# Gates of the first two routed experts spread by TensorE; the last two down products with their third token tile held back

## The chip, the cores and the metric

The program runs on 8 cores of one Trainium2 chip. Every core computes two of the sixteen batches, with the same instructions and without talking to the others. The time is device microseconds of the slowest core. TensorE (PE) multiplies matrices, VectorE (DVE), ScalarE (ACT) and GpSimd (POOL) do the rest of the arithmetic, and SyncE (SP) issues most DMAs.

## The reference, cut to what matters

A state-space kernel makes 256 tokens out of x, 128 text tokens are appended, and a self-attention block with a residual follows. Behind it stands a mixture of experts, and the change touches only that:

```python
up_s = jnp.einsum('th,seh->tse', xt, shared_up)              # 2 shared experts
shared = jnp.einsum('tse,she->th', gelu(up_s), shared_down)
probs = softmax(xt @ router_w.T)                             # 16 routed experts
topk_p, topk_i = top_k(probs, 4)
gate = zeros_like(probs).at[arange(T)[:, None], topk_i].add(topk_p)
up_r = jnp.einsum('th,reh->tre', xt, routed_up)
act = gelu(up_r) * gate[:, :, None]
routed = jnp.einsum('tre,rhe->th', act, routed_down)
return shared + routed                                       # h + this
```

All 16 routed experts are computed for every token; a gate is zero where the token did not choose the expert. Per core and batch there are 384 tokens, 256 channels and 18 experts (0 and 1 shared, 2 to 17 routed) of 128 hidden units.

## The kernel before, in words

Three token tiles of 128 make a batch of 384 tokens. The order of the work is written out by hand, one list of steps for each engine (PE_STEPS, ACT_STEPS, DVE_STEPS, POOL_STEPS, SP_STEPS). A step is a name, a number, and behind the dot the batch of the core (0 or 1). Each engine goes through its list strictly in order and stops at a semaphore that isn't there yet.

An expert n of batch b passes through five steps. **F** (PE, `expert_up`) multiplies the transposed tokens by the up weights, in six matmuls of 384 columns, into one of two PSUM banks (av_ps for even, side for odd experts). **gelu** (ACT) writes `gated`. **mul** (DVE, `gate_expert`, line 876) multiplies `gated` by the gates of that expert, for routed experts only. **hi** (ACT, line 780) rounds it to `act_h`, **lo** (POOL, line 1057) makes the rest `act_l`. **Down** (PE, `expert_down`, lines 1110 to 1112) then multiplies by the down weights: three token tiles with three matmuls of 256 columns each, nine in all, added into a PSUM accumulator (ring place 2 for batch 0, place 0 for batch 1). The first two token tiles fill one PSUM bank of the place, the third lies in the next. Products are split in high and low parts, so each is three matmuls (`mm3`).

The gates come from the router: `choose` (DVE) makes a 128 x 16 table for each token tile, step gT turns it on PE, and DVE copies it to `gate_t`, 16 experts on partitions by 384 tokens (line 1037). A multiplication in `mul` needs an expert's row on all 128 partitions. SP therefore stores `gate_t` to DRAM (`gate_dram`, line 751) and loads it back, two experts at a time, broadcast over the partitions, 384 KB a load, into a ring of three buffers (`load_gates`, line 728). A load waits until the multiplications that read its buffer's former content are done.

Batch 0's experts are interleaved with the rest of batch 1's attention: oT0.1 and wo0.1 are its output projection, and ln_mean0.1 to ln_out0.1 on DVE its two norms, which end in hT0.1 on PE (line 1118). At the very end, Down14.1 to Down17.1 follow each other on PE, `fend` on DVE (line 1043) adds the accumulator to the residual in one instruction of 128 x 768, and SP stores batch 1's output in one DMA (line 758).

## Time and profile before

| | us |
|---|---|
| runs of the kernel | 249.82, 250.74 and 263.75; median 250.74 |
| the profiled execution, slowest core | 249.59 |
| its longest span, core 5 | 247.6 |
| spans of all cores | 243.7 (core 7) to 247.6 |
| core 5, busy: PE | 178.9 (72%) |
| core 5, busy: DVE | 167.8 (68%) |
| core 5, busy: ACT | 131.1 (53%) |
| core 5, busy: POOL | 110.8 (45%) |

A span goes from the first to the last instruction of a core; the 2.0 us between 247.6 and 249.59 lie around it. The experts fill the last 92 us, from 155.9 us on; there PE is busy nearly without a break, while DVE, ACT and POOL are about half idle. The rows below are mostly of core 5, the slowest in this execution, with core 7 and core 2 beside it. In a timeline row the number in brackets is how long the engine stood idle before the instruction, with what ended the wait. Matmuls are pipelined: one may begin before the one ahead has ended, so what a matmul costs in a row of them is the distance between two starts.

### The profile page before, as it was taken

Reading aid. Unit: us, or ns where it says so; the run is one execution under the profiler, and the core shown is the slowest. Engines: PE = TensorE matmul, PEld = TensorE weight load, DVE = VectorE, ACT = ScalarE, POOL = GpSimd, SP = SyncE. Lnnn points to the kernel's source line nnn. Section 1 sums busy time; section 2 is a strip of 40 time slices with the busy share of each in tenths; the row PEclk is TensorE's granted clock in tenths of the full one; section 3 lists DMA queues with packets and bytes.
Section 4 is the critical chain, followed back from the end, with each engine's and each line's share of the span. In section 5 each row is a group of like instructions: output and inputs, shape, how many; then the busy total and the mean of one; then the engine's idle time right before and its main releaser. Section 6 shows DMA issues by size and latency. Waiting matters only on the chain.

```text
span 247.3 us, 4610 instructions; the slowest of 8 cores (243.7 to 247.6 us)
## 1 busy us (share of the span) xinstructions
PE 178.6 (72%) x1689; PEld 137.2 (55%) x1689; DVE 167.4 (68%) x427; ACT 131.2 (53%) x197; POOL 111.1 (45%) x132
## 2 busy tenths in 40 slices
PE   0000000435799998988999989896999999999993
PEld 0000000434595753433334534795998999999993
DVE  3999999996898899999986673418773622222221
ACT  5201989002549646665779597623447644444440
POOL 6000599910999426666620110026453464444441
PEclk9999999965799999999999999997999999999999
DMA  3999500000036072000000000044232051432101
GB/s 84 312 324 323 159 0 0 3 3 3 5 121 260 3 281 106 2 5 2 6 1 0 5 0 1 7 115 140 66 117 76 0 168 29 153 101 68 63 0 64
DMA packets 8181, 19.65 MB, mean 79 GB/s; under 512 B 1152, under 2 KB 4960, under 8 KB 7776
## 3 DMA queue, kind: packets, MB, share of 16 engines
q1 hardware_dynamic: 7648, 18.81, 23.4%
q10 hardware_dynamic: 512, 0.56, 0.6%
q8 instruction: 13, 0.21, 0.4%
q14 instruction: 8, 0.07, 0.1%
HBM read 13.72 MB, written 0.84 MB: 59 GB/s over the span
## 4 chain that ended last, share of the span: by engine, by line
PE 53%; DVE 9%; ACT 4%; DMA 4%; POOL 2%; issue 2%; ACTq 0%; DVEq 0%
PE ring L1166 9%; PE ring L1110 7%; PE ring L1111 7%; PE ring L1112 7%; PE av_ps L1183 5%; ACT probs L827 4%; PE side L1110 3%; PE side L1111 3%; PE side L1112 3%; DVE m_neg L988 3%; DMA gates<-gate_dram 2%; PE av_ps L1111 2%; PE av_ps L1112 2%; PE av_ps L1110 2%; DMA gate_dram<-gate_t 1%
## 5 line engine op out<-in xcount | busy, mean ns | idle before, releaser
L1057 POOL TENSOR_TENSOR act_l<-gated,act_h 128x384 fp32r<-128x384 f32 x36 | 36.9, 1028 | 55.2 <-ACT act_h L780 55.1
L876 DVE TENSOR_TENSOR gated<-gated,gates 128x384 f32<-128x384 f32 x32 | 19.0, 597 | 41.4 <-ACT gated L769 35.7
L988 DVE TENSOR_REDUCE m_neg<-ring 128x2 f32<-128x768 f32 x48 | 44.2, 951 | 3.5 <-PE ring L1166 2.4
L827 ACT ACTIVATE probs<-ring 128x768 f32<-128x768 f32 x48 | 37.9, 810 | 14.7 <-PE ring L1166 10.8
L614 PE MATMUL kps<-GR,ZR 128*32 128x32 f32 x256 | 7.3, 240 | 49.3 <-DVE GI L411 49.3
L1166 PE MATMUL ring<-QK 64*128 64x384 f32 x192 | 33.9, 408 | 4.3 <-ACT probs L827 2.8
L614 PEld LDWEIGHTS kps<-GR,ZR 128*32 128x32 f32 x256 | 6.8, 154 | 49.6 <-issue 44.8
L1110 PE MATMUL ring<-dn_h,act_h 128*128 128x256 f32 x108 | 31.0, 287 | 2.4 <-POOL act_l L1057 2.4
L1166 PEld LDWEIGHTS ring<-QK 64*128 64x128 f32 x192 | 16.3, 184 | 28.3 <-issue 12.1
L780 ACT ACTIVATE act_h<-gated 128x384 fp32r<-128x384 f32 x36 | 18.8, 523 | 24.8 <-DVE gated L876 23.6
L1111 PE MATMUL ring<-dn_l,act_h 128*128 128x256 f32 x108 | 30.8, 285 | 0.0
L1112 PE MATMUL ring<-dn_h,act_l 128*128 128x256 f32 x108 | 30.6, 283 | 0.0
L1110 PEld LDWEIGHTS ring<-dn_h,act_h 128*128 128x128 f32 x108 | 20.6, 191 | 2.8 <-ACT act_h L780 2.7
L1183 PE MATMUL av_ps<-probs,v_aug 128*32 128x384 f32 x192 | 20.5, 498 | 0.8 <-ACT probs L827 0.7
L1112 PEld LDWEIGHTS ring<-dn_h,act_l 128*128 128x128 f32 x108 | 20.8, 193 | 0.0
L1111 PEld LDWEIGHTS ring<-dn_l,act_h 128*128 128x128 f32 x108 | 20.7, 191 | 0.0
L215 POOL TENSOR_TENSOR dn_l<-dn_raw,dn_h 128x512 fp32r<-128x512 f32 x9 | 11.3, 1274 | 10.9 <-DVE m_split L998 10.9
L215 POOL TENSOR_TENSOR up_l<-up_raw,up_h 128x512 fp32r<-128x512 f32 x9 | 11.3, 1279 | 8.7 <-DVE m_split L998 8.7
L769 ACT ACTIVATE gated<-side 128x384 f32<-128x384 f32 x18 | 8.8, 491 | 11.0 <-PE side L1112 10.8
L314 ACT ACTIVATE ZR<-VR 64x1152 f32<-64x1152 f32 (+1 forms) x4 | 4.5, 1114 | 16.2 <-DVE mark L514 15.5
L769 ACT ACTIVATE gated<-av_ps 128x384 f32<-128x384 f32 x18 | 8.8, 491 | 7.3 <-PE av_ps L1112 7.2
L1110 PE MATMUL side<-hT_h,up_h 128*128 128x384 f32 x36 | 12.6, 350 | 0.1
(238 smaller groups left out, 454.4 us busy)
## 6 DMA issues: line engine op xcount, KB each, us to landing
gates<-gate_dram SPq DMA_DIRECT2D x16, 384.0 KB, 3.6
up_raw<-in_w_up SPq DMA_DIRECT2D x1, 2304.0 KB, 16.6
dn_raw<-in_w_down SPq DMA_DIRECT2D x1, 2304.0 KB, 23.0
QK<-qk_h SPq DMA_DIRECT2D x8, 192.0 KB, 2.4
QK<-qk_h SPq DMA_DIRECT2D x4, 384.0 KB, 2.7
QK<-qk_l SPq DMA_DIRECT2D x8, 192.0 KB, 2.4
ws_raw<-in_w_small SPq DMA_DIRECT2D x1, 1040.0 KB, 10.1
out<-h SPq DMA_DIRECT2D x2, 384.0 KB, 2.5
```

Source lines behind the costliest of these rows:

```text
L215: return eng.tensor_tensor(l, raw, h.bitcast(f32), ALU.subtract)
L769: act.activation(gated[:, u % 3, :], up_ps[u % 2][:, 0:TOK], ACT.Gelu).then_inc(gelu_done, 1)
L780: act.activation(act_h[:, u % 3, :], gated[:, u % 3, :], ACT.Copy).then_inc(hi_done, 1)
L827: read(act.activation(probs[:, r % NP], psum(what, n, b).rearrange("p (e n) -> p e n", e=2)[:, :, 0:TOK], ACT.Exp), what, n, b, 2)
L876: dve.tensor_tensor(gated[:, u % 3, :], gated[:, u % 3, :], gates[at % GATE_RING][:, q % 2, :], ALU.mult) \
L988: read(dve.tensor_reduce(m_neg[b][:, n // NT // PART, n % NT, :, n // NT % PART], psum(what, n, b).rearrange("p (e n) -> p e n", e=2)[:, : ...
L1057: pool.tensor_tensor(act_l[:, u % 3, :], gated[:, u % 3, :], act_h[:, u % 3, :].bitcast(f32), ALU.subtract).then_inc(lo_done, 1)
L1110: pe.matmul(to, a[0], w[0], start=first, stop=False, **more)
L1111: pe.matmul(to, a[0], w[1], start=False, stop=False, **more)
L1112: return pe.matmul(to, a[1], w[0], start=False, stop=last, **more)
L1166: ins = pe.matmul(psum(what, n, b)[:, e * BANK:e * BANK + TOK], left[rows_e], right[rows_e, p, :], start=True, stop=True)
L1183: ins = pe.matmul(av_ps[32 * j:32 * j + 32, 0:TOK], v_aug[b][:, i, 4 * g + j, :], probs[:, (r + j // 2) % NP, j % 2, :], start=i == 0, sto ...
```

## The change

**Gates by PE.** A new step gb0.0 (`spread_gates`) stands in PE's list between F1.0 and oT0.1. It makes two fp32 matmuls: the moving operand is `gate_t` (16 x 384), the stationary one a column of the identity, repeated 128 times, which picks an expert's row and writes it to all 128 partitions. They write to the two banks of ring place 0, batch 1's accumulator, which is in use again only from Down0.1 on. The steps mul2.0 and mul3.0 read their gates there, in PSUM. SP's load0.0 is gone; the loads of batch 0 are seven instead of eight, and the ring of buffers counts from the third routed expert on.

**Held back.** Down16.1 issues its first two token tiles only. Down17.1 issues its own first two, signals `first_tiles`, then issues the third tile of Down16.1 and its own third. DVE adds in two instructions, 128 x 512 behind `first_tiles` and 128 x 256 behind the last matmul, and SP stores the output in two DMAs of 256 KB and 128 KB.

```diff
...
-    logit0.0:3 av11.1 o3.1:3 F0.0 gT0.0:1 F1.0 oT0.1:1 F2.0 F3.0 Down0.0 wo0.1:1 Down1.0 F4.0 Down2.0 F5.0 Down3.0
+    logit0.0:3 av11.1 o3.1:3 F0.0 gT0.0:1 F1.0 gb0.0 oT0.1:1 F2.0 F3.0 Down0.0 wo0.1:1 Down1.0 F4.0 Down2.0 F5.0 Down3.0
...
@@ -134,12 +134,13 @@
 """)
 
 SP_STEPS = spelled("""
-    k0.0 k1.0 mT0.0 k0.1 k1.1 mT1.0 mT2.0 mT3.0 mT0.1 mT1.1 mT2.1 mT3.1 gT0.0 load0.0 load1.0 load2.0 load3.0
+    k0.0 k1.0 mT0.0 k0.1 k1.1 mT1.0 mT2.0 mT3.0 mT0.1 mT1.1 mT2.1 mT3.1 gT0.0 load1.0 load2.0 load3.0
     load4.0 load5.0 load6.0 load7.0 gT0.1 load0.1 load1.1 load2.1 fend0.0 load3.1 load4.1 load5.1 load6.1 load7.1
     fend0.1
 """)
 
 ROUND, SIDE = 3, 3
+BY_PE = 2
 ACC = (2, 0)
 FIRST_UP = next(at for at, step in enumerate(PE_STEPS) if step[0] == "F")
 
...
@@ -722,9 +724,9 @@
             def _(sp):
                 def load_gates(c, b):
 
-                    at = b * EXPERTS // 2 + c
+                    at = (b * EXPERTS - BY_PE) // 2 + c
                     if at >= GATE_RING:
-                        sp.wait_ge(mul_done, 2 * (at - GATE_RING + 1))
+                        sp.wait_ge(mul_done, BY_PE + 2 * (at - GATE_RING + 1))
                     sp.dma_start(gates[at % GATE_RING], gate_dram[b, 2 * c:2 * c + 2, :].partition_broadcast(P)) \
                         .then_inc(gates_in[at % GATE_RING], 16)
 
@@ -750,13 +752,18 @@
                         drained(sp, "gT", 0, b)
                         sp.dma_start(gate_dram[b], gate_t).then_inc(gate_stored, 16)
                     elif what == "load":
-                        if n == 0:
+                        if n == (0 if b else BY_PE // 2):
                             sp.wait_ge(gate_stored, 16 * (b + 1))
                         load_gates(n, b)
                     elif what == "fend":
+                        to = out[b].rearrange("(i p) d -> p i d", p=P)
+                        first = NT - 1 if b == BATCH - 1 else 0
                         sp.wait_ge(out_ready, b + 1)
-                        sp.dma_start(out[b].rearrange("(i p) d -> p i d", p=P), h2[b][:, :, :]).then_inc(stored, 16)
-                sp.wait_ge(stored, BATCH * 16)
+                        if first:
+                            sp.dma_start(to[:, 0:first], h2[b][:, 0:first, :]).then_inc(stored, 16)
+                            sp.wait_ge(out_ready, b + 2)
+                        sp.dma_start(to[:, first:], h2[b][:, first:, :]).then_inc(stored, 16)
+                sp.wait_ge(stored, (BATCH + 1) * 16)
 
             @block.scalar
             def _(act):
@@ -870,10 +877,15 @@
                 def gate_expert(n, b):
 
                     u, q = expert_index(n, b), n - SHARED
-                    at = (b * EXPERTS + q) // 2
+                    at = (b * EXPERTS + q - BY_PE) // 2
                     dve.wait_ge(gelu_done, u + 1)
-                    dve.wait_ge(gates_in[at % GATE_RING], 16 * (at // GATE_RING + 1))
-                    dve.tensor_tensor(gated[:, u % 3, :], gated[:, u % 3, :], gates[at % GATE_RING][:, q % 2, :], ALU.mult) \
+                    if b == 0 and q < BY_PE:
+                        dve.wait_ge(gates_spread, 1)
+                        gates_q = ring[:, ACC[1], q * BANK:q * BANK + TOK]
+                    else:
+                        dve.wait_ge(gates_in[at % GATE_RING], 16 * (at // GATE_RING + 1))
+                        gates_q = gates[at % GATE_RING][:, q % 2, :]
+                    dve.tensor_tensor(gated[:, u % 3, :], gated[:, u % 3, :], gates_q, ALU.mult) \
                         .then_inc(mul_done, 1)
 
                 def first_norm(b):
@@ -1038,9 +1050,15 @@
                     elif what == "mul":
                         gate_expert(n, b)
                     elif what == "fend":
+                        whole = h2[b][:, :, :].rearrange("p i d -> p (i d)")
+                        first = (NT - 1) * D if b == BATCH - 1 else 0
+                        if first:
+                            dve.wait_ge(first_tiles, 1)
+                            dve.tensor_tensor(whole[:, 0:first], ring[:, ACC[b], 0:first], whole[:, 0:first], ALU.add) \
+                                .then_inc(out_ready, 1)
                         dve.wait_ge(down_done, (b + 1) * NEXP)
-                        whole = h2[b][:, :, :].rearrange("p i d -> p (i d)")
-                        dve.tensor_tensor(whole, ring[:, ACC[b], 0:NT * D], whole, ALU.add).then_inc(out_ready, 1)
+                        dve.tensor_tensor(whole[:, first:], ring[:, ACC[b], first:NT * D], whole[:, first:], ALU.add) \
+                            .then_inc(out_ready, 1)
 
             @block.gpsimd
             def _(pool):
@@ -1150,13 +1168,24 @@
                     if n == 0:
 
                         pe.wait_ge(place_drained[ACC[b]], 2 * PLACE_USES[ACC[b]])
-                    for i in range(NT):
-
-                        ins = mm3(ring[:, ACC[b], i * D:(i + 1) * D],
-                                  [x[:, u % 3, i * P:(i + 1) * P] for x in (act_h, act_l)],
-                                  (dn_h[:, n, :], dn_l[:, n, :]), n == 0 and i != 1, n == NEXP - 1,
-                                  skip_group_check=True)
-                    ins.then_inc(down_done, 1)
+                    def tile_of(n, i):
+
+                        u = expert_index(n, b)
+                        return mm3(ring[:, ACC[b], i * D:(i + 1) * D],
+                                   [x[:, u % 3, i * P:(i + 1) * P] for x in (act_h, act_l)],
+                                   (dn_h[:, n, :], dn_l[:, n, :]), n == 0 and i != 1, n == NEXP - 1,
+                                   skip_group_check=True)
+
+                    last = b == BATCH - 1 and n == NEXP - 1
+                    held_back = b == BATCH - 1 and n == NEXP - 2
+                    for i in range(NT - 1 if last or held_back else NT):
+                        ins = tile_of(n, i)
+                    if last:
+                        ins.then_inc(first_tiles, 1)
+                        tile_of(n - 1, NT - 1).then_inc(down_done, 1)
+                        ins = tile_of(n, NT - 1)
+                    if not held_back:
+                        ins.then_inc(down_done, 1)
 
                 def scores(what, n, b, p, left, right):
 
@@ -1184,6 +1213,16 @@
                                         probs[:, (r + j // 2) % NP, j % 2, :], start=i == 0, stop=i == NT - 1)
                     ins.then_inc(av_done, 1)
 
+                def spread_gates():
+
+                    pe.wait_ge(place_drained[ACC[1]], 2 * PLACE_USES[ACC[1]])
+                    drained(pe, "gT", 0, 0)
+                    for q in range(BY_PE):
+                        ins = pe.matmul(ring[:, ACC[1], q * BANK:q * BANK + TOK],
+                                        ident[0:EXPERTS, q:q + 1].to_broadcast([EXPERTS, P]), gate_t,
+                                        start=True, stop=True)
+                    ins.then_inc(gates_spread, 1)
+
                 def keep_warm(count):
 
                     for n in range(count):
```

PE where the gates are spread: F1.0's end, then oT0.1, then F2.0. Before:

```order
L1110 MATMUL side<-hT_h,up_h 128x384
L1111 MATMUL side<-hT_l,up_h 128x384
L1112 MATMUL side<-hT_h,up_l 128x384
L1118 MATMUL ring<-ident,xa 128x128 [waits place_drained3,place_drained1]
L1118 MATMUL ring<-ident,xa 128x128 x5
L1110 MATMUL av_ps<-hT_h,up_h 128x384 [waits gelu_done]
L1111 MATMUL av_ps<-hT_l,up_h 128x384
```

With the change:

```order
L1128 MATMUL side<-hT_h,up_h 128x384
L1129 MATMUL side<-hT_l,up_h 128x384
L1130 MATMUL side<-hT_h,up_l 128x384
L1221 MATMUL ring<-gate_t,ident 128x384 [waits place_drained1,place_drained0]
L1221 MATMUL ring<-gate_t,ident 128x384
L1136 MATMUL ring<-ident,xa 128x128 [waits place_drained3,place_drained1]
L1136 MATMUL ring<-ident,xa 128x128 x5
L1128 MATMUL av_ps<-hT_h,up_h 128x384 [waits gelu_done]
L1129 MATMUL av_ps<-hT_l,up_h 128x384
```

Two matmuls of 384 columns stand ahead of oT0.1, behind the copy of `gate_t` (place_drained1) and the end of the last exponential that used place 0; nothing else on PE moves there.

PE at the end of the program: the last six matmuls of Down16.1 and the beginning of Down17.1. Before:

```order
L1110 MATMUL ring<-dn_h,act_h 128x256
L1111 MATMUL ring<-dn_l,act_h 128x256
L1112 MATMUL ring<-dn_h,act_l 128x256
L1110 MATMUL ring<-dn_h,act_h 128x256
L1111 MATMUL ring<-dn_l,act_h 128x256
L1112 MATMUL ring<-dn_h,act_l 128x256
L1110 MATMUL ring<-dn_h,act_h 128x256 [waits lo_done,hi_done]
L1111 MATMUL ring<-dn_l,act_h 128x256
L1112 MATMUL ring<-dn_h,act_l 128x256
L1110 MATMUL ring<-dn_h,act_h 128x256
L1111 MATMUL ring<-dn_l,act_h 128x256
L1112 MATMUL ring<-dn_h,act_l 128x256
```

With the change, from Down16.1's second token tile on:

```order
L1128 MATMUL ring<-dn_h,act_h 128x256
L1129 MATMUL ring<-dn_l,act_h 128x256
L1130 MATMUL ring<-dn_h,act_l 128x256
L1128 MATMUL ring<-dn_h,act_h 128x256 [waits lo_done,hi_done]
L1129 MATMUL ring<-dn_l,act_h 128x256
L1130 MATMUL ring<-dn_h,act_l 128x256
L1128 MATMUL ring<-dn_h,act_h 128x256
L1129 MATMUL ring<-dn_l,act_h 128x256
L1130 MATMUL ring<-dn_h,act_l 128x256
L1128 MATMUL ring<-dn_h,act_h 128x256
L1129 MATMUL ring<-dn_l,act_h 128x256
L1130 MATMUL ring<-dn_h,act_l 128x256
```

The wait for Down17.1's activations stands three matmuls earlier; Down16.1's third tile has moved behind Down17.1's first two.

## Rows read from the trace of the kernel before

**Rows 1.** Spans and granted clock of two of the eight cores.

```profile
core 2: 246.4 us, clock 1.000
...
core 5: 247.6 us, clock 0.963
```

**Rows 2.** Chain that ended last, core 5: start us, us, engine, tile, line.

```profile
158.47 3.00 DMA gate_dram<-gate_t
161.49 6.04 DMA gates<-gate_dram
...
168.82 1.00 POOL act_l L1057
```

**Rows 3.** Timeline, core 5, PE: start us, us, line, operation, idle before.

```profile
158.86 0.34 PE L1112 MATMUL side<-hT_h,up_l 128*128 128x384 f32 x1
...
169.96 0.35 PE L1110 MATMUL ring<-dn_h,act_h 128*128 128x256 f32 x1 [2.74 <-POOL act_l L1057]
...
171.09 0.51 PE L1110 MATMUL side<-hT_h,up_h 128*128 128x384 f32 x1
...
174.50 0.29 PE L1111 MATMUL ring<-dn_l,act_h 128*128 128x256 f32 x1
```

**Rows 4.** Windows, core 5, PE: stretch, busy (count), clock, DMA share, GB/s.

```profile
171.00:175.00 4.00, 4.00 (x20) 0.57 0.44 88
```

**Rows 5.** Timeline, core 7, SyncE's DMA queue: the store of the gates.

```profile
158.48 0.36 SPq L751 DMA_DIRECT2D gate_dram<-gate_t  x1
```

**Rows 6.** Timeline, core 7, DVE: gate multiplications and the final addition.

```profile
163.55 1.03 DVE L876 TENSOR_TENSOR gated<-gated,gates 128x384 f32<-128x384 f32 x2 [1.71 <-DMA gates<-gate_dram]
...
167.85 0.56 DVE L876 TENSOR_TENSOR gated<-gated,gates 128x384 f32<-128x384 f32 x1 [0.21 <-DVE mv L860]
...
239.90 0.96 DVE L1043 TENSOR_TENSOR h<-ring,h 128x768 f32<-128x768 f32 x1 [3.17 <-PE ring L1112]
```

**Rows 7.** Timeline, core 7, PE: F4.0, Down2.0, F5.0, hT0.1 begin.

```profile
166.01 0.33 PE L1110 MATMUL av_ps<-hT_h,up_h 128*128 128x384 f32 x1
...
167.07 0.28 PE L1110 MATMUL ring<-dn_h,act_h 128*128 128x256 f32 x1
...
168.12 0.34 PE L1110 MATMUL side<-hT_h,up_h 128*128 128x384 f32 x1
...
178.22 0.85 PE L1118 MATMUL ring<-ident,xa 128*128 128x128 f32 x6 [0.38 <-DVE xa L1021]
```

**Rows 8.** Waits of PE, core 2, 155 to 248 us, in total.

```profile
PE ring L1110 <- POOL act_l L1057: 1.5, 1, 1.5
...
PE ring L1118 <- DVE xa L1021: 0.6, 1, 0.6
```

**Rows 9.** Timeline, core 2, DVE: the final addition.

```profile
242.43 0.96 DVE L1043 TENSOR_TENSOR h<-ring,h 128x768 f32<-128x768 f32 x1 [3.17 <-PE ring L1112]
```

**Rows 10.** Chain, core 5: eight fp32 records of 384 columns, four column groups.

```profile
149.08 0.78 PE av_ps L1183 x8
```

**Rows 11.** Tile gates, core 2: issue to landing of the sixteen loads.

```profile
DMA to landing us min/median/max: 4.5/5.1/7.6
```

**Rows 12.** Timeline, core 5, end of the program, all engines.

```profile
241.26 1.02 POOL L1057 TENSOR_TENSOR act_l<-gated,act_h 128x384 fp32r<-128x384 f32 x1 [1.12 <-ACT act_h L780]
...
242.05 0.28 PE L1112 MATMUL ring<-dn_h,act_l 128*128 128x256 f32 x1
...
242.52 0.28 PE L1110 MATMUL ring<-dn_h,act_h 128*128 128x256 f32 x1
...
243.78 0.96 DVE L1043 TENSOR_TENSOR h<-ring,h 128x768 f32<-128x768 f32 x1 [3.17 <-PE ring L1112]
244.76 0.39 SPq L758 DMA_DIRECT2D out<-h  x1
```

**Rows 13.** DMA issues, core 5: count, KB each, median us to landing.

```profile
QK<-qk_h SPq DMA_DIRECT2D x8, 192.0 KB, 2.4
QK<-qk_h SPq DMA_DIRECT2D x4, 384.0 KB, 2.7
```

5 lines of the change are left out of this document (4 added, 1 removed).

## The prediction

> **What bounds the kernel now.** I began with the spans. Core 5 is the slowest with 247.6 us; core 2, with 246.4, becomes important further down [rows 1]. The chain of core 5 names what its end hangs on: the store of the gates takes 3.00 us, the first load of them 6.04 us, and only then come mul2.0, hi2.0 and lo2.0, which ends at 169.82 us [rows 2]. PE's timeline shows the price: Down2.0 begins at 169.96 after 2.74 us of idleness [rows 3]. A second price follows. In the stretch from 171 to 175 us the granted clock is 0.57 on average, so PE ran mostly at 1.2 instead of 2.4 GHz after that pause, and did 20 matmuls in 4 us [rows 4]. From the end of that stretch PE is the bound to the last product.
>
> Core 7 is the experiment that the chip made for me. Its gates were stored at nearly the same moment, 158.48 us [rows 5], but its first multiplication could begin at 163.55 [rows 6], 5.07 us later, where core 5 needed 158.47 to 167.53, 9.06 us. Core 7's Down2.0 begins without a pause at 167.07 [rows 7], its final addition at 239.90 [rows 6], against 243.78 on core 5 [rows 12]. So the round trip through DRAM costs core 5 nearly all of these 3.88 us.
>
> **The change, part by part.** All sums are for core 5 unless another core is named.
>
> *The pause goes.* mul2.0 needs gelu2.0 and the spread gates. gate_t is complete when its store is issued, 158.47; F1.0's last matmul starts at 158.86 [rows 2, 3]. So the spread finds its operand ready and waits for nothing. With the two new matmuls done near 160.5, mul2.0 and mul3.0 run in the order DVE already has, some 4 us before PE comes to Down2.0: minus 2.74 us. Reading the gates from PSUM instead of SBUF can make a multiplication a little longer or not; it is covered by those 4 us, so nothing. If that cover were gone, it would be a tenth of 0.56 us, twice.
>
> *The clock.* 13 matmuls start between 171.09 and 174.50: six of an F and seven of a Down, in 3.41 us [rows 3]. At full clock an F's six take 167.07 - 166.01 = 1.06 us and a Down's nine 168.12 - 167.07 = 1.05 us [rows 7], so these 13 take 1.06 + 7/9 x 1.05 = 1.88. Minus 1.53 us, as long as PE has no new pause. Bounds: minus 1.53 and 0.
>
> *The spread itself.* It stands on PE's path in front of all that follows. No row shows an fp32 matmul over the whole array with 384 columns. The nearest is the weighting of the values: eight records, for four matmuls of 384 columns and 32 output channels each, take 0.78 us [rows 10]. That is fewer than 384 cycles of 2.4 GHz a record, so the four column groups must run together, and each matmul is two records of at most 0.39 us in a row. Two whole-array matmuls then cost four such records, 1.56 us; a part of 0.39 is the loading of four separate weight blocks, so I take 1.4. The lower end is the price of two matmuls at the rate of an F's, 2 x 1.06 / 6 = 0.35 us; the upper end 1.56. Plus 1.4 us. By the Trainium skill, "FP8 and Floating Point Precision", section TensorE Precision Notes, true fp32 goes through the array in four passes; that is an estimate of 2 x 4 x 384 / 2.4 GHz = 1.28 us, and the sum would be 0.1 us lower.
>
> *What becomes late instead.* oT0.1, and with it xT_l, wo0.1 and batch 1's norm chain, shift by the same 1.4 us as PE, so they keep the distance that core 7 shows: there PE waited 0.38 us at hT0.1 [rows 7], and core 5 did not, because its PE was slow. Plus 0.4 us.
>
> *The loads that stay.* SP's queue loses one load; now the first one carries experts 4 and 5 and is issued at the same moment as load0.0 was. It lands at 167.53 as that did [rows 2]. mul4.0 comes at 167.85 on core 7 [rows 6], so at 167.85 + 1.4 = 169.25 with the change: 1.7 us of room. The later loads wait for the same multiplications as before. Cost nothing; the cover is that room.
>
> The final addition of core 5 thus begins at 243.78 - 2.74 - 1.53 + 1.4 + 0.4 = 241.3. Core 7 confirms it from the other side: 239.90 + 1.4 = 241.3. But core 5 is then no longer the slowest. On core 2 PE waited 1.5 us for Down2.0 and 0.6 us at hT0.1 [rows 8], at full clock (1.000 in [rows 1]); it gets 1.5 and some 0.2 back and pays 1.4, so its final addition moves from 242.43 [rows 9] to 242.1 and its span from 246.4 to 246.1. The slowest span falls from 247.6 to 246.1: minus 1.5 us.
>
> *The end.* lo17.1 ends at 241.26 + 1.02 = 242.28 [rows 12]; lo2.0's end and Down2.0's start are 0.14 us apart [rows 2, 3], so Down17.1 can't begin before 242.42. Held-back Down16.1 has its last start at 242.05, one matmul (1.05 / 9 = 0.12) before 242.17 [rows 7, 12]. PE waits 0.25 us that it did not before, and DVE's addition begins 1.26 us after Down17.1's nine matmuls start (243.78 - 242.52); with twelve it is 242.42 + 1.26 + 0.35 = 244.03 for the last part and 0.7 us earlier, 243.33, for the first. An addition of 768 columns takes 0.96, one of 384 takes 0.56 [rows 6, 12]: 0.69 for 512, to 244.02, and 0.43 for 256, to 244.46. The second DMA goes out at 244.48, when SP has just finished issuing the first (0.39 us from 244.04), against 244.76 before: minus 0.28. Landing: 192 KB take 2.4 us and 384 KB 2.7 [rows 13], so 128 KB instead of 384 save up to 0.4; I take 0.3, as 256 KB run ahead of it. Together minus 0.6. Bounds: minus 0.7, and plus 1.2 if the second DMA only starts its 2.3 us once the first has landed (244.04 + 2.5 + 2.3 = 248.8 instead of 247.6; 2.5 and 2.3 lie on the line through these two rows).
>
> **Sum.** 1.5 and 0.6 make minus 2.1 us on the profiled execution's own 249.59: 247.5 us. That execution lies 1.15 us under the median of 250.74, the middle one of 249.82, 250.74 and 263.75; the first two are what I compare with. The ends of the spread (0.35 and 1.56) give 246.4 to 247.7, the mild ends of the tail another 0.5, and what the cores' starts scatter by about 0.5: the forecast's own range is 246.0 to 248.6.
>
> **Rivals.**
>
> *Slower: the round trip was no burden.* If loads land as fast as on core 7, no PE waits for them, and the spread only costs its 1.4 us and the tail gives 0.6: 249.59 + 0.8 = 250.4. It decides where store and load together stay below 9.06 - 2.74 = 6.3 us. Against it: 9.06 us on core 5, a wait of 1.5 us on core 2 too, and it is the slowest core that counts; the timed runs are no shorter than the profiled one. By the Trainium skill, "SBUF — State Buffer", section The DMA setup-cost knee, a DMA takes about 2 us plus its bytes over 436 GB/s; that gives an estimate of 2.9 us for a load, and by that rule every core would be like core 7 and this rival would win. The trace disagrees with 6.04 us, and here the measurement decides. Chance 6%.
>
> *The wait only moves on.* If the first remaining load lands after 169.25, mul4.0 waits, and behind it in DVE's list batch 1's norm chain, and PE at Down4.0. The longest landing on core 2 is 7.6 us [rows 11]; such a one would come at 169.1, just in time. A landing of 9 us would cost about 1.3 us: 248.8. Chance 12%.
>
> *The split store costs.* The second DMA's own latency comes behind the first's, the upper bound above: 247.5 + 0.6 + 1.2 = 249.3. Chance 9%.
>
> *Nothing changes.* Another core or stage sets the end, such as one that starts its experts 2 us late: 249.6. Core 2 shows how quickly the gain on core 5 is capped. Chance 7%.
>
> *More than forecast.* The spread costs 0.35 and the tail gives its best, or the slowest core paused longer in the timed runs than in the profile: 246.0 or less, around 245.3. Chance 8%. The forecast itself has 58%.
>
> **How the numbers follow.** The point is the forecast's, 247.5. The range leaves out most of the slower rival, most of the last case and the outer part of two others: 246.0 to 249.5. A measurement of this kernel tells about 2% from no change, here 5 us. Faster by more than that needs 245.6 or less: most of the last case, 8%. Slower by more than that no case gives: 1%. Within: 91%.
>
> **What would show it.** PE's row for Down2.0 without a wait for act_l on every core, and a granted clock of 1.00 between 165 and 180 us; the spread's matmuls between F1.0 and oT0.1 with oT0.1's start 1.4 us later; mul2.0 near 162.5; a wait of DVE for a gates load at mul4.0 would be the second rival. At the end a pause of 0.25 us before Down17.1, two additions, and two stores issued 0.4 us apart, the second ending less than 2.5 us after its issue. The sum is wrong if PE's waits are gone and the slowest span is still above 247.

## The result

In 8 timed runs the changed kernel takes 248.48 us in the median (248.03 to 265.95), the kernel before 249.81 us in runs on the same chip (249.14 to 263.75). The ratio is 0.9947, with an interval of 0.9922 to 0.9973: about 1.3 us faster, and well within the 2% called "same". The forecast was 247.5 us, with a range of 246.0 to 249.5; it had the kernel 2.1 us faster than before. A second series of the same kernel, e9, gave 0.9952 (0.9936 to 0.9969). The profiled execution took 248.77 us, with a slowest span of 246.4 us. A few executions, the upper ends above and all eight of e1 among them, were disturbed on one or both dies and are left out of the ratios.

The spans and the mean granted clock, of three of the eight cores of the changed kernel:

```profile
core 2: 245.3 us, clock 1.000
...
core 6: 244.4 us, clock 0.972
core 7: 246.4 us, clock 1.000
```

Core 5, the slowest before [rows 1], now has 244.7 us. The slowest is core 7, which had the shortest span before, 243.7 us. Which core ends last has nothing to do with the gates any more. The row that explains it is the one where PE transposes the last head group of batch 1 (step o3.1), the last step ahead of F0.0, the first matmuls of the experts. It is called the **start** from here on. PE's timeline has it once for each core (start us, us, then the instruction and the idle time before it); these are cores 2, 6 and 7:

```profile
156.23 0.52 PE L1284 MATMUL side<-ident,o_t 128*128 128x128 f32 x3 [0.70 <-ACT o_t L796]
...
155.31 0.52 PE L1284 MATMUL side<-ident,o_t 128*128 128x128 f32 x3 [0.70 <-ACT o_t L796]
...
157.35 0.52 PE L1284 MATMUL side<-ident,o_t 128*128 128x128 f32 x3 [0.70 <-ACT o_t L796]
```

Span minus start is 245.3 - 156.23 = 89.07, 244.4 - 155.31 = 89.09 and 246.4 - 157.35 = 89.05 us. The other five cores give 89.08 to 89.21. Every core now needs the same 89.1 us from its start to its end, and the core that starts last ends last. In the profile before, the same difference runs from 88.05 (core 7) to 91.97 us (core 5), with a mean of 90.44, and start and span have next to nothing to do with each other (correlation 0.07; now 1.00).

The reason that the 89.1 us are the same everywhere is in the waits of PE from 155 to 248 us. Core 7 has two, and the other seven cores have the same two (who waited, for whom, us in total, times, longest):

```profile
PE side L1284 <- ACT o_t L796: 0.7, 1, 0.7
PE ring L1136 <- DVE xa L1033: 0.4, 1, 0.4
```

The wait for act_l that core 2 had [rows 8] is gone on every core. With it went the slow clock. PE in three stretches on core 5 (stretch, length and busy time with the count, granted clock, DMA share, GB/s):

```profile
163.00:167.00 4.00, 4.00 (x35) 1.00 0.57 190
167.00:171.00 4.00, 4.00 (x31) 1.00 0.29 111
171.00:175.00 4.00, 4.00 (x30) 1.00 0.17 69
```

The last stretch holds 30 matmuls where [rows 4] had 20, at 2.4 GHz instead of mostly 1.2. The price stands in PE's timeline on core 7, around the spread. The row of oT0.1 on core 5 before is the first of these two views, the changed kernel's core 7 the second:

```profile
158.86 0.34 PE L1112 MATMUL side<-hT_h,up_l 128*128 128x384 f32 x1
159.03 0.49 PE L1118 MATMUL ring<-ident,xa 128*128 128x128 f32 x3
```

```profile
160.57 0.34 PE L1130 MATMUL side<-hT_h,up_l 128*128 128x384 f32 x1
160.84 1.55 PE L1221 MATMUL ring<-gate_t,ident 16*128 16x384 f32 x4
162.32 0.87 PE L1136 MATMUL ring<-ident,xa 128*128 128x128 f32 x6
```

From F1.0's last matmul to oT0.1 it is 1.75 us instead of 0.17: 1.58 more. Of this, 0.10 lies ahead of the spread: the matmul ahead has had its 0.17 us at 160.74, and the spread begins at 160.84. From there to oT0.1 are 1.48 us. Read singly, the four records (two for each fp32 matmul) start 0.43, 0.32 and 0.32 us apart, and oT0.1 starts 0.41 behind the last. So the records take 0.32 us each, 1.29 in all, and 0.29 us are lost around them.

The multiplications on core 5 (DVE's timeline; mul2.0, mul3.0, then mul4.0, the first that reads a load):

```profile
163.15 0.55 DVE L888 TENSOR_TENSOR gated<-gated,ring 128x384 f32<-128x384 f32 x1
164.07 0.56 DVE L888 TENSOR_TENSOR gated<-gated,ring 128x384 f32<-128x384 f32 x1 [0.37 <-ACT gated L776]
...
169.38 0.56 DVE L888 TENSOR_TENSOR gated<-gated,gates 128x384 f32<-128x384 f32 x1 [0.21 <-DVE mv L867]
```

mul2.0 waits for nothing and reads PSUM in 0.55 us, as it read SBUF. mul4.0 doesn't wait for a DMA.

The end, on core 7, all engines:

```profile
240.73 1.02 POOL L1075 TENSOR_TENSOR act_l<-gated,act_h 128x384 fp32r<-128x384 f32 x1 [1.11 <-ACT act_h L787]
...
241.52 0.28 PE L1130 MATMUL ring<-dn_h,act_l 128*128 128x256 f32 x1
...
241.89 0.36 PE L1128 MATMUL ring<-dn_h,act_h 128*128 128x256 f32 x1
...
242.87 0.69 DVE L1057 TENSOR_TENSOR h<-ring,h 128x512 f32<-128x512 f32 x1 [2.79 <-PE ring L1130]
...
243.26 0.28 PE L1130 MATMUL ring<-dn_h,act_l 128*128 128x256 f32 x1
243.58 0.42 DVE L1060 TENSOR_TENSOR h<-ring,h 128x256 f32<-128x256 f32 x1
243.59 0.39 SPq L763 DMA_DIRECT2D out<-h  x1
244.03 0.46 SPq L765 DMA_DIRECT2D out<-h  x1
```

Down17.1 begins 0.37 us after the matmul ahead of it, of which 0.12 is that matmul: the pause of 0.25 us. It begins 0.14 us after act_l is ready (240.73 + 1.02 = 241.75). The first part of the addition runs while PE does the last products, and only the part of 0.42 us is left behind them, where 0.96 stood before [rows 12]. The last store is issued 0.45 us after the last addition's start, and the DMA issues (count, KB each, median us to landing) say what it takes:

```profile
gates<-gate_dram SPq DMA_DIRECT2D x15, 384.0 KB, 3.6
...
out<-h SPq DMA_DIRECT2D x1, 384.0 KB, 2.5
...
out<-h SPq DMA_DIRECT2D x1, 256.0 KB, 2.1
...
out<-h SPq DMA_DIRECT2D x1, 128.0 KB, 2.0
```

The store of 384 KB is batch 0's, the other two are the halves of batch 1's.

### The profile page after: what moved, and what is told of

Its sections match the earlier page's. It is cut to its first block, busy times and chain, and to the rows that moved or that the text cites. A ratio compares the mean times of both kernels' runs of the same rounds, so it can differ in the third digit from the quotient of the medians.

```text
span 246.4 us, 4620 instructions; the slowest of 8 cores (244.2 to 246.4 us)
## 1 busy us (share of the span) xinstructions
PE 180.5 (73%) x1693; PEld 137.7 (56%) x1693; DVE 167.9 (68%) x428; ACT 131.6 (53%) x197; POOL 110.9 (45%) x132
## 4 chain that ended last, share of the span: by engine, by line
PE 53%; DVE 11%; ACT 4%; POOL 3%; issue 3%; ACTq 0%; DVEq 0%
PE ring L1195 9%; PE ring L1128 7%; PE ring L1129 6%; PE ring L1130 6%; PE av_ps L1212 5%; ACT probs L834 4%; PE side L1128 3%; PE side L1129 3%; DVE m_neg L1000 3%; PE side L1130 3%; PE av_ps L1130 2%; PE av_ps L1129 2%; PE av_ps L1128 2%; DVE h L960 1%; DVE xa L950 1%
## 5 line engine op out<-in xcount | busy, mean ns | idle before, releaser
L834 ACT ACTIVATE probs<-ring 128x768 f32<-128x768 f32 x48 | 38.0, 811 | 14.7 <-PE ring L1195 10.8
L888 DVE TENSOR_TENSOR gated<-gated,gates 128x384 f32<-128x384 f32 x30 | 18.0, 603 | 34.2 <-ACT gated L776 33.9
L1128 PE MATMUL av_ps<-hT_h,up_h 128*128 128x384 f32 x36 | 12.4, 345 | 0.0
```

Source lines behind the costliest of these rows:

```text
L834: read(act.activation(probs[:, r % NP], psum(what, n, b).rearrange("p (e n) -> p e n", e=2)[:, :, 0:TOK], ACT.Exp), what, n, b, 2)
L888: dve.tensor_tensor(gated[:, u % 3, :], gated[:, u % 3, :], gates_q, ALU.mult) \
L1128: pe.matmul(to, a[0], w[0], start=first, stop=False, **more)
```

## The experiments

**Theory.** The changed kernel takes the wait for the gates and the slow clock behind it away on all cores, but pays the spread on all cores too, also on those that had hardly waited. What is left is set by the latest start, where before the waits decided as well. **Rivals.** The round trip had been no burden and only the tail gives something; the spread is nearly free and the loss is elsewhere; or the freed DMA queue rather than the freed PE makes the difference.

### Each half alone

e1 and e5 are the spread with the old end; e2 is the new end with the gates loaded from DRAM:

```diff
 e1, e5
-                    last = b == BATCH - 1 and n == NEXP - 1
-                    held_back = b == BATCH - 1 and n == NEXP - 2
+                    last = held_back = False
-                        first = (NT - 1) * D if b == BATCH - 1 else 0
+                        first = 0
 e2
-    logit0.0:3 av11.1 o3.1:3 F0.0 gT0.0:1 F1.0 gb0.0 oT0.1:1 ...
+    logit0.0:3 av11.1 o3.1:3 F0.0 gT0.0:1 F1.0 oT0.1:1 ...
-    ... mT3.1 gT0.0 load1.0 load2.0 load3.0
+    ... mT3.1 gT0.0 load0.0 load1.0 load2.0 load3.0
-BY_PE = 2
+BY_PE = 0
```

> The kernel before with the gates of experts 2 and 3 spread by PE, and its old end (one addition, one store). The theory: the two halves of the change add up, the tail is worth 0.5 us of the 1.3 measured, so this is 0.8 us faster than before (ratio 0.997), with no wait of PE for Down2.0 and oT0.1 1.6 us later than before on every core. Rival, the split tail costs what it was to save: then this part alone brings 1.8 us or more (0.993 or less). Rival, the round trip of the gates was no burden: this is 1.6 us slower than before.

e1 gave no ratio (median 257.31 us) and was run again as e5.

> The kernel before with the gates of experts 2 and 3 spread by PE, and its old end; its first measurement gave no clean comparison. The theory now: the end is worth 0.5 us (the tail alone gave 0.9979), so this part alone is 0.8 us faster than before, 0.997. On every core the last addition comes 85.9 us after oT's transposes of the last heads, and the slowest core is the one that begins its experts latest. Rival, the parts don't add up and the split tail only pays once the pause is gone: this is as fast as before.

**e5:** 0.9998 (0.9985 to 1.0012), 249.64 us against 249.60. The gates by PE alone change nothing that can be measured. The profile says why: PE waits on no core for a gate, and span minus start is 89.88 us on average, with a correlation between start and span of 0.95. So the slowest span is again a matter of the starts. Over the runs, the mean of the eight cores' spans is even longer, 246.16 us against 245.76 before; the slowest one of the eight is 247.37 against 247.50. The average core pays 0.40 us net, and the slowest gains 0.13. In the profiles alone the average core seems to gain 0.56 us (89.88 against 90.44). That 90.44 is one execution of a kernel whose waits scatter, and the runs decide against it.

> The kernel before with the held-back tiles, two additions and two stores at the end, and all gates through DRAM. The theory: 0.5 us faster (0.998): the final store's issue 0.3 us nearer to the end of the last up product, and its landing 0.2 to 0.3 shorter. Rival, the second store waits for the first: 0.5 us or more slower. PE's pause before Down2.0 stays as in the kernel before on seven cores of eight.

**e2:** 0.9979 (0.9961 to 0.9996), 249.08 us against 249.78. The difference between e5 and the changed kernel in span minus start gives the tail without the scatter of runs: 89.88 - 89.12 = 0.76 us, or 0.3%; the interval of e2 holds it. Since e2 has the old gates, its profile shows once more what these do. Its cores, in us:

| core of e2 | start | wait of PE for act_l | span |
|---|---|---|---|
| 0 | 157.21 | 1.2 | 246.3 |
| 1 | 155.30 | 0 | 243.4 |
| 2 | 156.04 | 2.7 | 247.6 |
| 3 | 156.29 | 0.2 | 244.4 |
| 4 | 154.97 | 0.4 | 243.2 |
| 5 | 155.60 | 2.1 | 245.7 |
| 6 | 155.28 | 2.7 | 246.7 |
| 7 | 155.70 | 2.85 | 246.7 |

The wait and its clock decide the order as much as the start does. It would be easy to think that a late core waits less, so that the wait hides its lateness. Core 0 beside core 2 looks like it, but core 4 starts first of all and waits 0.4 us. Over the eight cores, start and wait have a correlation of 0.00 here, -0.20 in the kernel before and -0.52 in e4, so this isn't shown. Nor does the wait bring the cores' ends closer together. Over the runs, the slowest span lies 1.8 us above the mean of the eight in e2 and 1.6 to 1.8 in the kernel before, but 1.1 and 1.0 in the two series of the changed kernel.

Cores 2 and 7 differ in the clock behind the pause, though the pauses are alike. Core 2 first, then core 7; PE from 171 to 175 us:

```profile
171.00:175.00 4.00, 4.00 (x21) 0.62 0.15 55
```

```profile
171.00:175.00 4.00, 4.00 (x30) 1.00 0.51 85
```

After 2.74 us of idleness core 2 did 21 matmuls, with a granted clock of 0.62; after 2.85 us core 7 did 30 at 1.00, which is 2.4 GHz.

### What the round trip and the spread cost

e3 has the old end and gives the first two routed experts gates that cost nothing. They are two rows of the down weights, loaded at the same place as load0.0 but without waiting for the store; no spread. So these kernels leave out the router's gates for the two experts. e8 is the same with the new end.

```diff
 e8 (e3 is the same against the kernel before, whose condition is n == 0)
-                    sp.dma_start(gates[at % GATE_RING], gate_dram[b, 2 * c:2 * c + 2, :].partition_broadcast(P)) \
+                    source = gate_dram[b, 2 * c:2 * c + 2, :]
+                    if at == 0:
+                        source = w_down[0:2, 0:TOK]
+                    sp.dma_start(gates[at % GATE_RING], source.partition_broadcast(P)) \
-                        if n == (0 if b else BY_PE // 2):
+                        if n == (0 if b else 1):
```

> The kernel before, but the gates of experts 2 and 3 of batch 0 are taken from two rows of the down weights, an input, loaded right behind the issue of the store without waiting for it, so this part of the result is not computed from the router. It shows what the round trip costs when nothing is paid for its removal. The theory: PE's pause before Down2.0 and its slow clock are gone, and no matmul is added, so it is 1.6 us faster than the spread alone and 2.4 us faster than before (0.990). Rival, the scatter of the cores' starts caps the gain: not more than 1.3 us faster than before, and within 0.5 us of the spread alone.

> The changed tail, and the gates of experts 2 and 3 of batch 0 taken from two rows of the down weights without waiting for the store, so this part of the result is not computed from the router; no spread on PE. It is the floor for every way of bringing the gates. The theory: the free gates alone gave 0.9943 and the tail 0.9979, together 0.992, 247.8 us; the changed kernel lies 0.7 us above it, less than the 1.6 us of the spread, as far as loads land late here too. Rival, the spread costs its whole 1.6 us on the slowest core: 246.9 us.

**e3:** 0.9943 (0.9921 to 0.9965), 248.47 us. **e8:** 0.9918 (0.9902 to 0.9934), 247.50 us. Such gates are worth 0.57% or 1.4 us, and with the tail 0.82% or 2.0 us, about 0.3% more than the change gave. In the mean of the eight cores e3 has 244.60 us, against 246.05 in the runs of the kernel before beside it: the wait and the clock cost the average core 1.45 us. The spread costs each core a little more than that. From the start to the final addition it is 84.25 us on the seven cores of e3 where PE doesn't wait, and 85.88 in e5: the spread costs 1.62 us.

e8 isn't the lowest that any way of bringing the gates could reach. Its loads from the down weights land late on some cores, mul2.0 comes 9.15 us after the start on average instead of 7.86 in e3, and PE waits for act_l on four cores, 0.3 to 1.6 us. Down2.0 on core 4:

```profile
168.80 0.35 PE L1131 MATMUL ring<-dn_h,act_h 128*128 128x256 f32 x1 [1.58 <-POOL act_l L1078]
```

e4 keeps the spread on PE and uses none of it: the gates come by DRAM, and the end is the old one.

```diff
-BY_PE = 2
+BY_PE = 0
-                    for q in range(BY_PE):
+                    for q in range(2):
+    (load0.0 back in SP's list, the end as in e5)
```

> The kernel before with the two spreading matmuls on PE, but nobody reads what they write; all gates come through DRAM. It separates the pause from the clock. The theory: on a core that waits for the gates the added 1.6 us lie inside the wait, so Down2.0 starts when it did; the pause is below 1.2 us, and the granted clock stays at 1.00 behind it, which gives back up to 1.5 us on the cores that fell to half clock. Since the slowest core is mostly one of these, 0.5 us faster than before (0.998). Rival, the clock's loss is not tied to the pause: then it is lost here as well, and the kernel is 0 to 1.6 us slower than before.

**e4:** 1.0022 (1.0002 to 1.0043), 250.79 us. The kernel did not get faster as expected, it got slightly slower. The mechanism behind the expectation is there: the spread fills a part of the pause, which is at most 1.40 us in the whole profile, and no core lost its clock behind it. Down2.0 on core 7 (PE's timeline):

```profile
169.96 0.35 PE L1128 MATMUL ring<-dn_h,act_h 128*128 128x256 f32 x1 [1.40 <-POOL act_l L1075]
```

But mul2.0 comes 11.46 us after the start on average, against 10.76 before. Span minus start is 90.99 us against 90.44. So 0.7 us of the cover were given back by gates that landed later. Most of it is the store. It is issued 2.83 us after the start in both kernels. The first load, which waits until the store has landed, goes out 5.73 us after the start on average, against 5.19 before. Core 7 of e4, whose start is at 155.31, from SP's timeline:

```profile
158.14 0.36 SPq L753 DMA_DIRECT2D gate_dram<-gate_t  x1
161.55 12.88 SPq L730 DMA_DIRECT2D gates<-gate_dram  x5
```

In each of the two profiles the load follows within 1.6 us of the store on two cores, and on the other six it goes out 5.2 to 5.9 us after the start before and 6.0 to 6.3 in e4. In e6 and e11 below, whose spread reads copies of `gate_t`, it goes out at 4.4 on all sixteen cores. Why the store takes longer beside the spread stays open. Over the runs the mean span is 0.73 us longer, but the slowest one only 0.07 (247.76 against 247.69); most of the 0.5 us of the ratio lies around the spans. The run is still of use. It says that keeping the clock by filling the pause is no gain by itself: with the full 1.6 us of the spread in PE's way, span minus start is 0.55 us longer.

### A cheaper spread

e6 splits `gate_t` on DVE into a high and a low part and spreads both in single-pass matmuls, with selecting columns that DVE makes beforehand. e11 spreads the rounded high part only. Both have the new end.

```diff
+                            dve.tensor_copy(gate_hl[0], gate_t).then_inc(gate_split, 1)
+                            dve.wait_ge(gate_split, 2)
+                            dve.tensor_tensor(gate_hl[1], gate_t, gate_hl[0].bitcast(f32), ALU.subtract) \
+                                .then_inc(gate_split, 1)
 ...
-                    drained(pe, "gT", 0, 0)
-                    for q in range(BY_PE):
-                        ins = pe.matmul(ring[:, ACC[1], q * BANK:q * BANK + TOK],
-                                        ident[0:EXPERTS, q:q + 1].to_broadcast([EXPERTS, P]), gate_t,
-                                        start=True, stop=True)
+                    for part in range(2):
+                        pe.wait_ge(gate_split, 2 + part)
+                        for q in range(BY_PE):
+                            ins = pe.matmul(ring[:, ACC[1], q * BANK:q * BANK + TOK], picks[:, q, :],
+                                            gate_hl[part], start=part == 0, stop=part == 1)
 e11: range(1), start=True, stop=True, no low part
```

> The changed kernel, but DVE splits the transposed gates into a high and a low part, and PE spreads them in four single-pass matmuls of 384 columns instead of two in full fp32. It changes one cost only, the spread on PE's path. The theory: four matmuls at the 0.18 us of an up product's take 0.7 us instead of 1.6, with at most 0.3 us of waiting for the low part, so 0.6 to 0.9 us come off every core: 0.7 us faster than the changed kernel, 2.0 us faster than before (0.992). Rival, PE's 1.6 us in the spread are covered by something else (the norm chain of batch 1, the loads for experts 4 and 5): nothing comes off, 0.995.

> As the split spread, but PE spreads the rounded high part of the gates alone, in two single-pass matmuls; the low part of the gates of experts 2 and 3 is left out. It continues the row of prices on PE's path: 1.6 us in the changed kernel, 1.0 in the split spread (both seen in their timelines), 0.6 here. The theory: every 0.1 us of it is 0.1 us of every core's span, so 1.0 us faster than the changed kernel, 0.6 us slower than the free gates with the tail (0.9918): 0.994. Rival, the slowest core hides part of it: within 0.3 us of the changed kernel.

PE's timeline in e6 (core 3) and in e11 (core 4), from F1.0's last matmul to oT0.1:

```profile
160.00 0.34 PE L1141 MATMUL side<-hT_h,up_l 128*128 128x384 f32 x1
160.26 0.62 PE L1233 MATMUL ring<-gate_h,picks 16*128 16x384 f32 x2
160.73 0.51 PE L1233 MATMUL ring<-gate_l,picks 16*128 16x384 f32 x2
```

```profile
159.81 0.34 PE L1138 MATMUL side<-hT_h,up_l 128*128 128x384 f32 x1
160.07 0.61 PE L1230 MATMUL ring<-gate_h,picks 16*128 16x384 f32 x2
160.62 0.76 PE L1144 MATMUL ring<-ident,xa 128*128 128x128 f32 x5
```

oT0.1 follows at 161.17 in e6. From F1.0's last matmul to it are thus 1.17 us in e6 and 0.81 in e11, where it is 1.75 in the changed kernel and 0.17 without a spread: 1.0 and 0.64 us of cost instead of 1.58. At the 0.18 us of an F's matmul [rows 7], four single-pass matmuls are 0.71 us and two are 0.35; what is left is 0.29 in both, as in the changed kernel. Span minus start follows with 88.51 and 88.24 us instead of 89.12. **e6** gave 0.9955 (0.9938 to 0.9973), 248.58 us; **e11** 0.9917 (0.9898 to 0.9937), 247.78 us. By the span minus start e6 should have been 0.6 us or 0.2% better than the changed kernel, and its ratio isn't; the mean of the cores' spans over the runs is better by 0.46 us (244.91 against 245.37 in e9), the slowest span by 0.11 only (246.23 against 246.34). With eight cores whose starts scatter by more than that, a gain of 0.2% is at the edge of what these runs can tell. e11 lies below both of the kernels compared here, and level with e8, whose gates were not free on every core.

### Other ways to bring the gates

e7 goes without DRAM: two DMAs read an expert's row of `gate_t` from its one partition and write it to 128. e10 leaves the gates in DRAM, and holds the loads of experts 4 to 7 back until the first has landed. Both have the new end.

```diff
 e7
+                            for q in range(BY_PE):
+                                sp.dma_start(first_gates[:, q, :],
+                                             gate_t[q:q + 1, :].unsqueeze(1).to_broadcast([1, P, TOK])) \
+                                    .then_inc(gates_spread, 16)
 e10 (BY_PE = 0, load0.0 back, no gb0.0)
+                        if b == 0 and n == 1:
+                            sp.wait_ge(gates_in[0], 16)
```

> The changed kernel without the spread: the gates of experts 2 and 3 go from the tile in SBUF straight to 128 partitions by two DMAs of 192 KB, with no stop in DRAM; PE does nothing for them, and the tail is the changed one. The theory: the round trip was one store of 2.5 to 3 us and a load of 5 to 6 under eight cores' traffic; without the store, and before the big loads, the gates are there by 164 us, PE has no pause and pays nothing: 1.6 us faster than the changed kernel. Rival, reading one partition 128 times is slow, or the two DMAs land as late as the loads: a pause of 1 to 3 us comes back, and it is as slow as the kernel with the tail alone, 249.2 us.

**e7:** 1.0394 (1.0374 to 1.0415), 259.44 us. The DMA issues, SP's two windows (stretch, length, clock, DMA share, GB/s) and PE's Down2.0, all of core 2:

```profile
first_gates<-gate_t SPq DMA_DIRECT2D x2, 192.0 KB, 12.5
```

```profile
163.00:167.00 4.00, 1.00 0.83 26
167.00:171.00 4.00, 1.00 0.86 28
```

```profile
178.45 0.55 PE L1134 MATMUL ring<-dn_h,act_h 128*128 128x256 f32 x1 [9.91 <-POOL act_l L1081]
```

The two DMAs landed 9.4 and 15.6 us after their issue. The engines are busy at 0.83 to 0.86 and yet move 26 to 28 GB/s, where the gates' loads from DRAM ran beside each other at up to 190 in the window of the changed kernel above. By the Trainium skill, "SBUF — State Buffer", section Door 1: The DMA port swizzle (why `[64,N]` ≈ `[32,N]`), what a DMA moves depends on how many of 16 ports its partitions reach, and a transfer on partitions 0 to 3 was measured at 27.6 GB/s; `gate_t`'s rows 0 and 1 are the source here. The trace agrees with 26 and 28 GB/s. By that figure 384 KB take an estimated 14.2 us; the trace shows 15.6 for the second one, which shares its time with the first.

> The kernel with the changed tail and all gates through DRAM, no spread on PE; SP issues the second and third load of batch 0 only once the first has landed. The theory: the first load is slow because three loads of 384 KB for each of eight cores are under way together (on core 5 before, the traffic rose to its full rate only 5 us after the issue); alone it lands in 3.5 to 4 us, PE's pause is below 0.5 us on most cores, and it comes close to the kernel with free gates: 0.993. The second load then lands near 168.5, some 0.7 us late for experts 4 and 5, which PE does not feel. Rival, the first load is slow by itself, as all cores read at once from few rows of DRAM: the first pause stays at 1 to 2.7 us and a second one comes at Down4.0: 0.998 to 1.005.

**e10:** 0.9972 (0.9958 to 0.9987), 249.08 us. The first multiplication does come earlier, on average 9.19 us after the start instead of 10.8. Counted from the issue of the first load it is 4.0 us, against 5.2 to 5.7 in the three profiles with the old order (before, e2, e4). So the loads behind the first had indeed slowed it. The gain goes elsewhere. On core 4 DVE waits 3.80 us for the first load and then 2.32 us at mul4.0 for the one that was held back, and PE waits 2.0 us in two places for act_l:

```profile
166.09 1.03 DVE L890 TENSOR_TENSOR gated<-gated,gates 128x384 f32<-128x384 f32 x2 [3.80 <-DMA gates<-gate_dram]
...
171.76 0.56 DVE L890 TENSOR_TENSOR gated<-gated,gates 128x384 f32<-128x384 f32 x1 [2.32 <-DMA gates<-gate_dram]
```

The wait is spread out, and the end result lies where e2, the tail alone, lies.

> The changed kernel itself once more, beside the others of this comparison. The parts gave 0.9998 (spread) and 0.9979 (tail), together 0.9977, and the whole gave 0.9947 with an interval from 0.9922 to 0.9973. The theory that the parts add up: 0.997 now. Rival, the two help each other by 0.8 us: 0.9945 again.

**e9** is the changed kernel once more beside the later experiments: 0.9952 (0.9936 to 0.9969), 248.71 us. Its profile repeats the start's role: span minus start 89.08 us, correlation 1.00.

### What they tell apart

| kernel | ratio | interval | span - start, mean us |
|---|---|---|---|
| before | 1 | | 90.44 |
| changed | 0.9947 | 0.9922–0.9973 | 89.12 |
| changed, e9 | 0.9952 | 0.9936–0.9969 | 89.08 |
| tail alone, e2 | 0.9979 | 0.9961–0.9996 | 89.70 |
| gates alone, e5 | 0.9998 | 0.9985–1.0012 | 89.88 |
| free gates, e3 | 0.9943 | 0.9921–0.9965 | 88.32 |
| free gates and tail, e8 | 0.9918 | 0.9902–0.9934 | 88.38 |
| spread unused, e4 | 1.0022 | 1.0002–1.0043 | 90.99 |
| high and low part, e6 | 0.9955 | 0.9938–0.9973 | 88.51 |
| high part alone, e11 | 0.9917 | 0.9898–0.9937 | 88.24 |
| staggered loads and tail, e10 | 0.9972 | 0.9958–0.9987 | 89.03 |
| direct gates and tail, e7 | 1.0394 | 1.0374–1.0415 | 99.76 |

The last column is one execution of each kernel. Where PE waits for no gate, the cores of a profile agree in it within 0.6 us, in three of five profiles within 0.2. In e3, with one wait of 0.5 us, they lie within 1.3. Where several cores wait (before, e2, e4, e7, e8, e10) it scatters by 2 to 4 us.

The theory holds: the wait and its clock are gone, the spread is paid on every core, and the latest start then sets the end. The rival by which the round trip is no burden falls with e3, and so does the one of a nearly free spread with e5 and e11. e3 keeps all eight loads and gains 1.4 us, and e5 has one load less and gains nothing, so it is the time of the first gates that counts, not the number of transfers.

One thing stays open. e5 and e2 together give 0.9998 x 0.9979 = 0.9977, and the whole gives 0.9947 and 0.9952. With the 0.76 us that the tail takes off span minus start, instead of e2's ratio, it is 0.9998 - 0.0030 = 0.9968, and the interval of e5 covers most of the other 0.0016 to 0.0021. It may be chance of the starts; that the two halves help each other isn't shown, nor excluded. The mean spans over the runs leave the same gap: plus 0.40 us in e5, minus 0.60 in e2, minus 0.46 in e9.

## Why the prediction was right, and where it missed

*The pause and the clock: right.* Down2.0 begins without a wait on every core, where 2.74 us stood [rows 3]; the clock from 163 to 175 us is 1.00, where the stretch from 171 to 175 had 0.57 [rows 4]. The wait of 0.4 us at hT0.1 appears on all cores, as forecast, with 0.36 to 0.38.

*The loads that stay: right.* mul4.0 begins at 169.38 on core 5 and waits for no DMA; the forecast had put it at 169.25, from core 7's row. By the Trainium skill's rule from the prediction ("SBUF — State Buffer", section The DMA setup-cost knee) a load is estimated at 2.9 us; here the loads take 3.3 to 5.7 on core 7, with a median of 3.6. That is nearer to the page than the 6.04 of core 5's first load before, whose sixteen loads had a median of 4.4.

*mul2.0: late, without effect.* It was forecast near 162.5 and came at 163.15 on core 5, since it stands behind xT_l in DVE's list. The cover was there.

*The spread: a little undersized.* I took 1.4 us within 0.35 to 1.56. It is 1.58 in the rows and 1.62 from start to addition, just outside. The matmuls themselves are 4 x 0.32 = 1.29 us, for which the Trainium skill, "FP8 and Floating Point Precision", section TensorE Precision Notes, with its four passes gave the estimate of 1.28: the trace agrees, better than with my 1.4 from [rows 10]. What I had left out are the 0.29 us that PE loses around them, although everything that it waits for is long there.

*The tail: a little undersized the other way.* 0.76 us instead of 0.6, where my best was 0.7. The pause of 0.25 us, the two additions of 0.69 and 0.42, and the stores 0.44 us apart came as written. The last 128 KB landed in 2.0 us and 384 KB in 2.5, so the landing gave 0.5 where I had taken 0.3 off 2.7 [rows 13].

*The slowest span: the step that failed.* "The slowest span falls from 247.6 to 246.1: minus 1.5 us", with "what the cores' starts scatter by about 0.5" outside the sum. For the starts of that one execution it was good: core 2 starts at 156.23 us in both profiles, and its span was forecast at 246.1 - 0.6 = 245.5 and is 245.3. But I took the starts for given, and read off which core would be slowest. With the wait gone, the slowest span is the latest start plus 89.1 us. The profile before has the lowest latest start of all thirteen profiles, 156.23 us; the other twelve have 156.50 to 157.99, with a mean of 157.10. So 0.87 us were missing, on the one term that I had treated as noise. The runs agree: the slowest span of the changed kernel is 246.3 us on average in both series, which makes a latest start of about 157.2 us. Alone, the gates' part of the change was forecast at minus 1.5 us, and e5 measures nothing (0.9998). The starts and the spread's 0.2 us make 1.1 of that; the other 0.4 is the gap that stays open above. The start's lateness comes from early in the program: in the profiled execution of the changed kernel core 7 begins the first score matmuls at 77.54 us and core 6 at 75.53, 2.0 us apart, and both reach their start 79.8 us later.

*The average core.* The rival "the round trip was no burden" had 6% and was judged on the slowest core. For the average core it is nearly right: e5's mean span is 0.40 us longer than before, since the wait and the clock had cost the average core 1.2 to 1.45 us (1.6 - 0.4 in e5, 1.45 in e3), less than the 1.6 us that it now pays.

*The sum.* What lies around the slowest span in the profiled execution is 248.77 - 246.4 = 2.4 us instead of 2.0; over all runs it is 2.2 to 2.3 against 2.1 to 2.2, and the other kernels have 1.8 to 2.6, so that the 0.1 us may be scatter. 247.5, plus 0.87 for the latest start, plus 0.1, give 248.5 us, and the median is 248.48; that they meet so closely is luck. The spread costs 0.2 more than forecast and the tail gives 0.2 more, and the two cancel. That the time fell inside the range doesn't make the gates' part right.

## What to carry to other kernels

Before a wait is replaced by work of a fixed length on every core, compare that length with what the average core waits and not with the slowest core's wait. Read the scatter of the cores' arrival from more than one profile, since once the wait is gone the latest arrival sets the end. Then look at the time from a fixed point of the program to the end on each core: where nothing waits for a DMA it shows gains of 0.2 us, which the whole time of eight cores can't. A spread over all partitions by PE costs two records for each fp32 matmul, 0.32 us each at 384 columns; where a rounded value is enough it is 0.64 us for two rows, and 0.29 of that is lost around the matmuls.

## What the runs showed of the hardware

- **A pause of 2.4 to 2.9 us may or may not cost the clock.** Pauses of 2.42 us (before, core 1), 2.73 (e2, core 6) and 2.74 (before, core 5; e2, core 2) were followed by a mean granted clock of 0.57 to 0.68 from 171 to 175 us, a mix of 1.2 and 2.4 GHz; one of 2.85 us (e2, core 7) wasn't, nor were those of 2.21 us (before, core 3) and of 1.40 in e4. The length of the pause alone doesn't tell.
- **A DMA from one SBUF partition to 128 goes at 26 to 28 GB/s** while the DMA engines show a share of 0.83 to 0.86 (e7); 192 KB took 9.4 us, and the second 15.6.
- **PE loses 0.29 us around the spread**, beside its matmuls, in the changed kernel, e6 and e11. Ahead of the spread its weight load stands idle for 0.25 us, and in e6 and e11 the weight load of oT0.1 behind it does so again; in the kernel before, oT0.1's weight load follows without idle time. Why isn't shown.
- **The store of 24 KB lands early or late.** From its issue to that of the load that waits for it are 1.5 to 1.6 us on some cores, and 2.4 to 3.0 on the others without the fp32 spread (before, e2, e10), 3.0 to 3.6 with it (changed, e4, e5, e9). In e6 and e11 it is 1.5 to 1.6 on all cores.
- **Staggered loads.** With the later loads held back, the first multiplication came 1.2 us or more sooner after the issue of its load (e10: 4.0 us against 5.2 to 5.7), so part of the 6.04 us [rows 2] was the loads that follow, of this core or of the others.
- **The cores come to the same step of the program up to 2.5 us apart** (155.53 to 157.99 us in e10, 155.05 to 157.35 in the changed kernel), and different cores are late in different executions.
